# Scores over all 128 rows, value-table spreading over 64 rows in the turning banks, and two unused products ahead of each unit's transposes

### Which function is being tuned?

```python
# memory part, per head: two top-16 searches over 64 keys, 16 best of their sums
kv_scores, indices = _pk(x, Wq_pk, pk_keys)            # softmax of the 16 best, their row numbers
k = einsum('bnhk,bnhkd->bnhd', kv_scores, keys_table[ind])
v = einsum('bnhk,bnhkd->bnhd', kv_scores, values_table[ind])
sim = einsum('bihd,bjhd->bhij', q, k)                  # q = x @ Wq * 64 ** -0.5
sim = where(causal, sim, neg)
out = einsum('bhij,bjhd->bhid', softmax(sim), v)       # then @ Wo
```

### What was edited?

Each unit's turn now begins with two full products (identity x `wo`, 128 rows, 512 columns) into its first turning bank, ahead of the wait for the exponentials; the transposes then overwrite the bank. The memory scores contract over 128 rows: the queries of each head are stored in their own 128-row slice with zeros in the other half. The spreading works in quarters of four entries instead of halves of eight, in two 64-row strips of 128 columns instead of four 32-row strips of 64, and writes two turning banks instead of four score banks. The one-hot factors are made in eight smaller steps for each tile instead of four, and the builds stand after the turn in their slot. The bands come first in several slots. The attention queries are made in their own step, later than the memory queries.

```diff
@@ -104,19 +105,21 @@
 
     units = [("rel", r + 2, h) for h in range(H1)] + [("pk", r - 1, h) for h in range(H2)]
     slots = [
-        ([("top", r + 1, 0), ("top", r + 1, 1), ("lows", r, 0), ("hot", r, 0, 0)], [("mixT", r - 1, 4)]),
-        ([("top", r + 1, 2), ("top", r + 1, 3), ("band", r - 1, 5), ("build", r, 0, 0)], [("mix", r - 1, 5)]),
-        ([("next", r + 1, 0), ("next", r + 1, 1), ("next", r + 1, 2), ("hot", r, 0, 1)], [("mixT", r - 1, 5), ("wo", r - 2)]),
-        ([("next", r + 1, 3), ("cand", r + 1), ("store", r - 2), ("band", r, 0), ("build", r, 0, 1)],
-         [("turnv", r - 1), ("q", r + 3), ("mix", r, 0)]),
-        ([("rot", r + 3), ("second", r + 1, 0)], [("apply", r, 0), ("mixT", r, 0)]),
-        ([("second", r + 1, 1), ("soft", r + 1), ("lows", r, 1), ("hot", r, 1, 0), ("band", r, 1)], [("wout", r + 2), ("mix", r, 1)]),
-        ([("ln", r + 2), ("build", r, 1, 0)], [("mixT", r, 1)]),
-        ([("pick", r + 1, 0), ("hot", r, 1, 1), ("band", r, 2)], [("xT", r + 2), ("mix", r, 2)]),
-        ([("pick", r + 1, 1), ("build", r, 1, 1)], [("qT", r + 2), ("mixT", r, 2)]),
-        ([("sim", r + 2), ("pick", r + 1, 2), ("band", r, 3)], [("apply", r, 1), ("mix", r, 3)]),
-        ([("pick", r + 1, 3), ("weigh", r + 1)], [("mixT", r, 3)]),
-        ([("band", r, 4)], [("index", r + 1), ("mix", r, 4)]),
+        ([("band", r - 1, 5), ("top", r + 1, 0), ("top", r + 1, 1), ("lows", r, 0), ("hot", r, 0, 0)],
+         [("mixT", r - 1, 4), ("build", r, 0, 0)]),
+        ([("top", r + 1, 2), ("top", r + 1, 3), ("hot", r, 0, 1)], [("build", r, 0, 1), ("mix", r - 1, 5)]),
+        ([("band", r, 0), ("next", r + 1, 0), ("next", r + 1, 1), ("next", r + 1, 2), ("hot", r, 0, 2)],
+         [("mixT", r - 1, 5), ("build", r, 0, 2), ("wo", r - 2)]),
+        ([("next", r + 1, 3), ("cand", r + 1), ("store", r - 2), ("hot", r, 0, 3)],
+         [("turnv", r - 1), ("q", r + 3), ("build", r, 0, 3), ("mix", r, 0)]),
+        ([("rot", r + 3), ("band", r, 1), ("second", r + 1, 0)], [("apply", r, 0), ("mixT", r, 0)]),
+        ([("second", r + 1, 1), ("soft", r + 1), ("lows", r, 1), ("hot", r, 1, 0)], [("wout", r + 2), ("build", r, 1, 0), ("mix", r, 1)]),
+        ([("band", r, 2), ("ln", r + 2), ("hot", r, 1, 1)], [("mixT", r, 1), ("build", r, 1, 1)]),
+        ([("pick", r + 1, 0), ("hot", r, 1, 2)], [("xT", r + 2), ("build", r, 1, 2), ("mix", r, 2)]),
+        ([("band", r, 3), ("pick", r + 1, 1), ("hot", r, 1, 3)], [("pkq", r + 2), ("mixT", r, 2), ("build", r, 1, 3)]),
+        ([("sim", r + 2), ("pick", r + 1, 2)], [("apply", r, 1), ("mix", r, 3)]),
+        ([("band", r, 4), ("pick", r + 1, 3), ("weigh", r + 1)], [("mixT", r, 3), ("qT", r)]),
+        ([], [("index", r + 1), ("mix", r, 4)]),
     ]
     ok = lambda s: first <= s[1] < limit
     return [([s for s in before if ok(s)], u if ok(u) else None, [s for s in between if ok(s)])
@@ -209,17 +212,17 @@
                 for bank in range(4):
                     s_last[bank] = ("dve", self.total["dve"])
                 at = 0
-            elif kind in ("sim", "build"):
+            elif kind == "sim":
                 scores(step, [0, 1, 2, 3])
                 for bank in range(4):
                     self.total["act"] += 1
                     s_last[bank] = ("act", self.total["act"])
                 self.exp[step] = self.total["act"]
                 at = 0
-            elif kind == "qT":
-                turned(step)
-                turned(("pkT", step[1]))
-            elif kind in ("q", "wo", "wout", "xT", "index", "turnv", "mix", "mixT", "apply"):
+            elif kind == "build":
+                for i in range(2):
+                    turned(step + (i,))
+            elif kind in ("q", "qT", "pkq", "wo", "wout", "xT", "index", "turnv", "mix", "mixT", "apply"):
                 turned(step)
 
 
...
@@ -265,7 +268,9 @@
         work = union[:, 8192:8192 + 4 * S]
         table = union[:, 4096:8192].rearrange("p (c d) -> p c d", d=P)
         masked = union[:, 13056:14336]
-        low = union[:, 13056:14080].rearrange("p (g l) -> p g l", g=HALF)
+        low = union[:, 13056:13568].rearrange("p (g l) -> p g l", g=PART)
+        high = union[:, 13568:14080].rearrange("p (g a c) -> p g a c", g=PART, a=4)
+        same = union[:, 14080:14208].rearrange("p (g c) -> p g c", g=PART)
         probs = [work[:, i * S:(i + 1) * S] for i in range(2)]
         probsT = work[:, 2 * S:3 * S]
         mixed = [work[:, 3 * S + i * P:3 * S + (i + 1) * P] for i in range(2)]
...
@@ -305,11 +311,11 @@
         rowmax = sb("rowmax", [P, 2]); rowpart = sb("rowpart", [P, 2, 3])
         raw1 = sb("raw1", [P, H1, P]); inv1 = sb("inv1", [P, H1]); sum1 = sb("sum1", [P, H1, 3])
         raw2 = sb("raw2", [P, H2, P]); inv2 = sb("inv2", [P, H2]); sum2 = sb("sum2", [P, H2, 3])
-        x2T = sb("x2T", [D, P])
+        x2T = [sb("x2T", [D, P]), wk2, affine[0:D]]
         relo = sb("relo", [P, H1, D]); pko = sb("pko", [P, H2, D]); tl_o = sb("tl_o", [P, D])
         wtok = pko[:].rearrange("p h d -> p (h d)")[:, 0:PATCH // 2 * D].rearrange("p (a d) -> p a d", d=D)
         h1 = [sb(f"h1{i}", [P, D]) for i in range(4)]
-        q2T = [sb(f"q2T{i}", [P, 4, P]) for i in range(4)]
+        q2T = [sb(f"q2T{i}", [P, H2, P]) for i in range(2)]
         pkT = union[:, 15872:16384].rearrange("p (a b) -> p a b", a=4)
         best = sb("best", [P, 16, TOPK]); best_i = sb("best_i", [P, 16, TOPK], U32)
         i1s = sb("i1s", [P, H2, TOPK])
@@ -321,11 +327,10 @@
         index = [sb(f"index{i}", [P, NG * TOPK], U32) for i in range(2)]
         weightT = [sb(f"weightT{i}", [P, NG * TOPK]) for i in range(2)]
         drawn = sb("drawn", [P, ND * TOPK], U32); drawn_w = sb("drawn_w", [P, ND * TOPK]); chunk = sb("chunk", [P, ND * TOPK], U32)
-        high = union[:, 15872:16384].rearrange("p (g c) -> p g c", g=HALF)
...
@@ -606,20 +611,23 @@
 
                 def fill_pk(u):
                     _, t, h = u
-                    p0 = (h % 2) * DH2
                     if h == 0:
                         copied(("mixT", t, GROUPS - 1))
                     for (n, bank, last), g in zip(plan.s[u], blocks_of(u)):
                         score_bank((n, bank, last))
                         c, w = g * BANK, columns_of(u, g)
-                        pe.matmul(S_ps[:, bank * BANK:bank * BANK + w], q2T[t % 4][p0:p0 + DH2, h // 2, :],
-                                  kT[p0:p0 + DH2, h // 2, c:c + w], start=True, stop=True).then_inc(scores_ready, 1)
+                        pe.matmul(S_ps[:, bank * BANK:bank * BANK + w], q2T[t % 2][:, h, :], kT[:, h // 2, c:c + w],
+                                  start=True, stop=True).then_inc(scores_ready, 1)
 
                 def turn(u):
 
                     i = plan.unit[u] % 2
                     for n, g in enumerate(blocks_of(u)):
                         bank = turned_bank((u, n))
+                        if n == 0:
+                            stand(pe)
+                            for _ in range(2):
+                                pe.matmul(bank, ident[:], wo[:].rearrange("p h d -> p (h d)"), start=True, stop=True)
                         pe.wait_ge(freed["act"], at("act", plan.exp[u][n]))
                         stand(pe)
                         for c in range(0, columns_of(u, g), P):
...
@@ -714,25 +728,23 @@
                                              start=True, stop=True)
                     last.then_inc(turned, 1)
 
-                def build(t, e, half):
-
-                    pe.wait_ge(hot_ready, b * (NT * ND * 2) + (t * ND + e) * 2 + half + 1)
-                    uses = plan.s[("build", t, e, half)]
-                    for use in uses:
-                        score_bank(use)
+                def build(t, e, k):
+
+                    pe.wait_ge(hot_ready, b * (NT * ND * PARTS) + (t * ND + e) * PARTS + k + 1)
+                    banks = [turned_bank(("build", t, e, k, i)) for i in range(2)]
                     stand(pe)
-                    for g in range(HALF):
-                        for i, (_, bank, _) in enumerate(uses):
-                            r = slice(i * 32, (i + 1) * 32)
-                            c = bank * BANK + g * 2 * CHUNKS
-                            last = pe.matmul(S_ps[:, c:c + 2 * CHUNKS], low[r, g, :], high[r, g, :], start=True, stop=True)
-                            if g == HALF - 1:
-                                last.then_inc(scores_ready, 1)
+                    for g in range(PART):
+                        for i in range(2):
+                            r = slice(i * D, (i + 1) * D)
+                            last = pe.matmul(banks[i][:, g * P:(g + 1) * P], low[r, g, :], high[r, g].rearrange("p a c -> p (a c)"),
...
@@ -867,13 +879,11 @@
                     act.activation(drawn[:], bank[:, 2 * n:2 * n + m], ACT.Copy)
                     act.activation(drawn_w[:], bank[:, 2 * n + m:2 * n + 2 * m], ACT.Copy).then_inc(turned_kept, 1)
 
-                def keep_build(t, e, half):
```

(116 more changed lines are left out.)

### What did one profiled run look like?

One profiled execution on the slowest core, in us unless ns is written; L12 is line 12 of the kernel. 1 busy time (PEld: TensorE's weight loads), 2 busy tenths in 40 slices (PEclk: granted clock), 3 DMA queues, 4 the chain that ended last, 5 costly groups with the idle time before them and its releaser, 6 DMA issues.

```text
span 7009.5 us, 159247 instructions
## 1 busy us (share of the span) xinstructions
PE 5562.0 (79%) x51944; PEld 4185.1 (60%) x51944; DVE 4601.8 (66%) x16763; ACT 2741.3 (39%) x8003; POOL 4410.4 (63%) x4629
## 2 busy tenths in 40 slices
PE   4556787888888777888888778788888788888877
PEld 1245666666665665666666566666666566666655
DVE  1267777666765776766677677676666677776752
ACT  0033333444443334444444333444444434344434
POOL 0017777666665777666666677766666577766674
PEclk8667777878888777777788777777878877777778
DMA  5203332223222332322322233232322233323231
GB/s 109 60 10 89 90 91 83 81 73 89 81 72 67 88 90 79 87 83 73 81 79 79 74 91 90 76 87 75 82 72 80 71 90 91 88 75 86 72 86 45
DMA packets 298050, 554.57 MB, mean 79 GB/s; under 512 B 115572, under 2 KB 119668, under 8 KB 296692
## 3 DMA queue, kind: packets, MB, share of 16 engines
q0 software_dynamic: 149024, 308.58, 16.9%
q1 hardware_dynamic: 148214, 235.64, 11.0%
HBM read 535.73 MB, written 8.13 MB: 78 GB/s over the span
## 4 chain that ended last, share of the span: by engine, by line
PE 52%; DVE 21%; DVEq 8%; issue 8%; ACT 8%; POOL 2%; DMA 1%; SPq 0%; ACTq 0%; POOLq 0%
PE ps L615 10%; PE ps L741 10%; PE ps L728 6%; PE ps L626 6%; PE ps L642 4%; PE ps L604 4%; ACT union L835 4%; PE ps L759 2%; DVE rowpart L1071 2%; DVEq L1074 2%; PE ps L682 2%; ACT spread L874 2%; POOL union L501 2%; DVEq L1242 2%; PE ps L528 2%
## 5 line engine op out<-in xcount | busy, mean ns | idle before, releaser
L501 POOL DMA_INDIRECT union<-in_kv,index x4608 | 4396.7, 954 | 2209.0 <-issue 1616.4
L843 ACT ACTIVATE union<-ps 128x512 f32<-128x512 f32 (+3 forms) x1344 | 695.5, 552 | 1504.0 <-PE ps L626 1494.7
L835 ACT ACTIVATE union<-ps,rowmax 128x512 f32<-128x512 f32 (+3 forms) x1344 | 848.0, 643 | 838.3 <-DVE rowmax L1075 579.1
L615 PE MATMUL ps<-kT,q2T 64*128 64x512 f32 (+3 forms) x1536 | 882.1, 708 | 247.7 <-DVE scratch_v L1036 116.6
L626 PEld LDWEIGHTS ps<-ident,union 128*128 128x128 f32 x4800 | 673.0, 168 | 550.5 <-issue 549.1
L626 PE MATMUL ps<-ident,union 128*128 128x128 f32 x4800 | 821.6, 327 | 72.9 <-ACT union L835 42.8
L1071 DVE TENSOR_REDUCE rowpart<-ps 128x1 f32<-128x512 f32 (+3 forms) x1216 | 742.3, 645 | 168.4 <-PE ps L615 112.1
L728 PE MATMUL ps<-union 32*128 32x64 f32 x12288 | 572.1, 357 | 324.8 <-ACT union L835 323.6
L741 PEld LDWEIGHTS ps<-spread,union 128*128 128x128 f32 x6144 | 795.7, 215 | 1.9 <-issue 1.7
L741 PE MATMUL ps<-spread,union 128*128 128x128 f32 x6144 | 796.3, 297 | 0.2
L728 PEld LDWEIGHTS ps<-union 32*128 32x128 f32 x12288 | 543.0, 266 | 372.5 <-issue 372.3
(11 more groups left out here) (163 smaller groups left out, 7082.7 us busy)
## 6 DMA issues: line engine op xcount, KB each, us to landing
union<-in_kvd SPq DMA_DIRECT2D x768, 256.0 KB
union<-in_kv,index POOLq DMA_INDIRECT x4608
union<-in_x SPq DMA_DIRECT2D x4, 2048.0 KB, 13.0
union<-in_x SPq DMA_DIRECT2D x4, 1920.0 KB, 21.7
rot<-in_c_rot SPq DMA_DIRECT2D x48, 128.0 KB
xt<-xT_scratch SPq DMA_DIRECT2D x48, 32.2 KB
h_scratch<-kT POOLq DMA_DIRECT2D x4, 384.0 KB, 12.7
xT_scratch<-kT POOLq DMA_DIRECT2D x4, 384.0 KB, 3.5
```

Source lines behind the costliest of these rows:

```text
L501: pool.indirect_dma_start(rows[n % RING][:, s, :], None, a["kv"], bass.IndirectOffsetOnAxis(index[t % 2][:, at:at + 1], 0),).then_inc(gath ...
L615: pe.matmul(S_ps[:, bank * BANK:bank * BANK + w], q2T[t % 4][p0:p0 + DH2, h // 2, :], kT[p0:p0 + DH2, h // 2, c:c + w], start=True, stop=T ...
L835: act.activation(probs[i][:, g * BANK:g * BANK + w], S_ps[:, bank * BANK:bank * BANK + w], ACT.Exp, bias=rowmax[:, i:i + 1], accum_out=tot ...
L843: act.activation(probsT[:, g * BANK:g * BANK + w], bank[:, 0:w], ACT.Copy).then_inc(turned_kept, 1)
```

### How long did it take before?

| what | value |
|---|---|
| median of three runs (lowest to highest) | 7009.57 us (7003.23 to 7021.43) |
| profiled execution, its span | 7011.23 us, 7009.5 us |
| mean granted TensorE clock | 0.775 of full speed |
| TensorE busy / VectorE / ScalarE / GpSimd | 5562.0 / 4601.8 / 2741.3 / 4410.4 us |
| build matmuls (L728), busy | 572.1 us in 12288 records |
| apply matmuls (L741), busy, mean | 796.3 us, 6144 records of 297 ns |
| memory score matmuls (L615), busy | 882.1 us in 1536 records, 803 ns mean at 512 columns |
| idle of TensorE just before the transposes (L626) | 72.9 us |
| granted clock, 3593 to 3596 us and 3602 to 3605 us | 0.50 and 1.00 |

### What was predicted before the run?

TensorE was taken to bound the kernel for about half of the span, VectorE with its queue for 29%. The terms -250 - 150 + 550 - 450 gave -300 us, so 6710, shaded to 6760 us, between 6380 and 7200.

### What happened to the run time?

Slower: a run takes 2.9% more time than it did.

The changed kernel takes 7211.27 us (7207.07 to 7226.77) against 7014.23 us before (the median with a fourth run): a ratio of the mean times of 1.0286, 95% interval 1.0265 to 1.0308. It is slower by 197 us, where 6760 us had been forecast.

The account below looks back on a forecast made before the run.

Parts of the forecast that it names:

- waits that the new spreading removes: Builds' waits on score banks and fills' waits on copies to `spread`: 250 of 515 us counted as removed.
- build matmuls: Builds halve their records to 6144; two strips at once need about 400 us against 572 us, so about 150 us less.
- products, less what is hidden: Two 512-column products for each of 576 units, 1055 us at full clock; at TensorE's 52% of the chain, 550 us added.
- clock, all other work: TensorE's chain time all at full clock would save 670 us; two thirds, 450 us, counted as given back.
- The way that was named for slower: Products wholly in TensorE's stretches, clock still falling in later waits: +400 us, 7410 us; chance of slower 0.31.

### Why was the prediction wrong?

**The main cause.** The two unused products in each of the 576 units (a unit is one head of one tile) make the kernel slower: with them taken out and all else of the change kept, the kernel took 6798.84 us, 3.05% less than before the change; with them it took 7211.27 us. They cost 412 us. In the profiles they are 1166.8 us of TensorE's busy time; for that the rest of TensorE's work became 388 us shorter at the higher clock (5170.1 to 4782.2 us), and 362 us of its idle time was filled (1625.1 to 1263.0 us). 1166.8 - 388 - 362 leaves 417 us, the difference of the two profiled spans.

The prediction summed four terms to -300 us. What TensorE's busy and idle times show for them is +203 us:

| term | forecast, us | measured, us | from |
|---|---|---|---|
| waits that the new spreading removes | -250 | +178 | all of TensorE's idle time without the products, 1447.5 before, 1625.1 after |
| build matmuls | -150 | -68 | busy, 572.1 to 504.2 |
| products, less what is hidden | +550 | +805 | 1166.8 busy, 362 of idle time filled |
| clock, all other work | -450 | -712 | busy without products and builds, 4989.9 to 4278.0 |

Two steps failed: the part of the products that idle time was to hide, and the waits that were to go. The clock, sized too low, made up for 262 us of it. The timed kernels say the same: the rest of the change brought 215 us (6798.84 against 7014.23 us), not the 400 us of waits and builds, and the products cost 412 us net, where their price and the whole return of the clock had been put at +100 us.

**The products' price.** Their own time was sized well: 1.83 us a unit was forecast, and at full clock the trace shows 1.88 us. The share on the path was not: 52% of the chain was TensorE's, so 550 of 1055 us were counted, but 805 of 1167 us counted in the end. A share of the chain says where the time was, not how much of new work is hidden. The products stand at a place where TensorE had hardly waited (73 us before the transposes in the kernel before, 13 us in the changed one without the products). What they filled lies further on, mainly before the builds (701.4 to 506.6 us) and before the mixing products (186.2 to 69.9 us): 362 us, 31% of their time, where 48% had been counted. With the products over 32 rows, which left TensorE's other work as long as without any, the price alone was 802 us.

**Removed waits.** A build is a set of matmuls that spreads weights of a memory head into a matrix. The prediction counted 250 us of the 515 us that the builds waited for the score banks and the fills (the matmuls that write scores) for the copies out of them. Those waits did go, but others came. TensorE's idle time before the builds, before the change and with the change but without the products:

```profile
L728 PE MATMUL ps<-union 32*128 32x64 f32 x12288 | 572.1, 357 | 324.8 <-ACT union L835 323.6
L735 PE MATMUL ps<-union 64*128 64x128 f32 x6144 | 547.4, 327 | 701.4 <-DVE union L1257 347.3
```

The builds now waited for the one-hot factors, which VectorE makes in eight steps for a tile instead of four, and for ScalarE's copies; the weighing of the values waited 184 us for ScalarE's copies of mixed values. The trace names these releasers; no run undid the quarter steps or the place of the builds, so how much either costs stays open. Nor is all of the +178 us theirs: TensorE also waits longer where its own work gets shorter. With the products out, going from scores over 64 rows to 128 and changing nothing else, its busy time fell by 237 us and its idle time rose by 138 us. At that rate the 392 us by which TensorE's work became shorter without the products (5562.0 to 5170.1 us) would bring some 230 us of idle time, and the new spreading with its new places in the order would have removed about 50 us of waits, against the 250 us forecast. This is an estimate from those runs.

**The clock.** The busy time of the same 39656 records, builds and products left out, fell by 712 us and not 450, but less of it came through the products than the sum needed. Before the change a fill took 4.67 us after a gap, most of it at a clock of 0.50, and 2.74 us at 1.00. The rest of the change raised the mean clock from 0.775 to 0.842 without any products, and then the products had only 388 us left to win; put into the kernel before the change, where the clock stood lower, they won 762 us and cost 212 us net. The two ways to raise the clock, the products and the rest of the change, share one return: apart they are +3.01% and -3.05%, together +2.86%. The Trainium skill, "TensorE: Matmul & The Clock Gate", section "HAM oscillation — how this bites in real kernels", tells of a kernel whose waits between batches of matmuls put the clock back to half rate each time. The trace of the kernel before agrees, with 0.50 after the 3.24 us wait ahead of a build and 1.00 nine microseconds later.

**Scores over 128 rows.** The prediction gave them nothing. With the products out, taking the memory scores back to 64 rows cost 99 us (6897.45 against 6798.84 us) and took the clock from 0.842 to 0.812; the score matmuls at full clock take the same time over 64 and over 128 rows (2.41 and 2.42 us for 1280 columns). This was a real gain inside the change.

**Builds.** Half the records was read as less time. At full clock a build of 64 records took 2.01 us before; two builds of 16 records, which do the same work, take 2.32 us. What fell is the stretches at half clock.

**The way that was named for slower** (the products sit wholly in TensorE's stretches and the clock still falls in later waits, 7410 us) was half right. The products do sit there. The clock did still fall in some waits (it stood at 0.50 from 3613 to 3618 us, in and behind a wait of 3.38 us before the weighing), but its mean of 0.897 is the highest of all kernels timed here, and the time went up with it.

### What carries over to other kernels?

Filler work that holds the clock pays only by what the clock still has to give. Price it as its own busy time, and set against that the half-clock time left after every other change and the idle time that it fills. That was 26 to 37% of the filler's own time in the four kernels timed here with unused products, below the 48% that the share of the chain suggested, and most of it lay in waits further on, not at the place where the filler stood. Here the second filler cost more than the first (275 us after 138 us), so one is tried before two, and none as well. Scores over more rows at the same duration gained 99 us here, so a step of that kind is tried first; what storing the queries with zeros costs was not timed apart.

### What was not expected of the hardware?

- At equal columns the granted clock was higher with more rows in use. Scores over 128 instead of 64 rows took it from 0.812 to 0.842 and TensorE's busy time from 5406.7 to 5170.1 us, while TensorE idled more, 1625 against 1487 us.
- Two products of 512 columns over 32 rows left the other work at 5156.6 us (5170.1 without them); over 128 rows they took it to 4782.2 us. The 32-row products are as long (587 against 592 ns, the median record).
- A higher mean clock is not shorter work: with the 32-row products the mean clock was 0.858, above the 0.842 without them, and the other work took the same time. The mean is taken over the whole span, the products' own time included. They took 2.21 us a unit (1271.8 us for 576), where a unit at full clock shows 1.98 us and one at half clock 3.78 us, so most of them ran at full clock (an estimate). Which work ran at which clock has to be read from the work's durations.
